# Two buffers for the query and key rows of the first stage, and a new order of its steps

## The chip, the cores and the metric

One Trainium2 chip, one NeuronCore. The metric is the device time of one execution in microseconds; the median of several runs counts. All kernels here work in float32 but for the rows named as BF16 below.

## What is computed

The input x has 16 samples of 512 tokens with 64 channels of two signals. Cut to what matters:

```python
def _attn(q, k, v, scale):                       # four of these, head width 8 for q and k
    w = jax.nn.softmax(jnp.einsum('bld,bmd->blm', q, k) / scale, axis=-1)
    return jnp.einsum('blm,bmd->bld', w, v)
h = concat([inter_ecg + alpha * intra_ecg, inter_pcg + gamma * intra_pcg], -1)     # 16 x 512 x 128
z = layernorm(h)
embs = relu(z @ We1 + be1) @ We2 + be2
K, Q = split(relu(z @ Wk1 + bk1) @ Wk2 + bk2)
h = h + softmax(Q @ K.T) @ embs
z = layernorm(h)                                  # 8192 tokens
probs = softmax(z @ Wr, axis=0)                   # per expert over all tokens, 8 experts
# each expert takes its 1024 best tokens: gelu(z @ W1 + b1) @ W2 + b2, weighted, added to h
```

The change lies in the first stage, which makes h and the table of z and router logits. The selection of the tokens and the experts come behind it and are not touched.

## The kernel before

The kernel has three blocks. The first runs over the 16 samples; the second finds the 1024 tokens of each expert; the third gathers, computes and scatters them. The first block is the stage of the change. It has no scheduler: for every engine a table (`ORDER_TEXT`, lines 55 to 80) writes out the order of named steps in one *turn*. A word such as `P1.4@2` means: part 4 of step P1, for the sample whose number is the turn's plus 2. So one turn works on several samples at once. `run_all` (L399) runs the table for the turns -3 to 17; the turns 4 to 11 are a loop of the program, the others are written out. `BANK_TEXT` gives every matmul step its banks of PSUM: 4 and 5 are the two double banks `scores`, 0 and 1 are `tmisc`, 2 and 3 `mmisc`. A step of TensorE waits (in `slots`, L960) until the last user of its bank has been read, and for its inputs.

The steps, with the engine and the line of the profile:

- A_K, A_Q (PE L996): projections of a sample's rows into the stacked key and query rows. ScalarE's PART1 (L625, L627), VectorE's REST (L747) and ScalarE's PART2 (L636) split them into BF16 parts; GpSimd's STACK (L552) adds the parts into `q_st` (k = 0, 1) and `k_st` (k = 2, 3).
- P1.0 to P1.7 (PE L1025): scores of one sample, query on partitions, two matmuls of 64 rows each; VectorE's MAX (L755) takes the row maxima. SPLIT (DVE L767 to L774), NM (PE L1032), NM_CP (ACT L658) and the transfer AUG (SP L483) put the negative maxima as six more rows into `q_st`.
- P2.0 to P2.7 (PE L1042): the same scores with key on partitions and the maxima subtracted; ScalarE's EXP (L667) makes `pT`, GpSimd's SUM (L565, L574) adds it up.
- V, V_CP (PE L1013, ACT L650): values. PV, PV_CP (PE L1067, ACT L677): weighted values. DEN, DEN_CP, DEN_T, RDEN: the softmax sums (PE L1052, ACT L673, PE L919, DVE L779). OT (PE L919), NORM (DVE L788), ADD (DVE L800): the result h of the first attention.
- M_STAT, M_RSTD, M_XN (DVE L806 to L812, POOL L582 and L585, DVE L817): layernorm. M_XNT, M_XNT_CP (PE L919, ACT L683): its transpose. M_HIDK, M_HIDE (PE L1086) with their ReLU on ScalarE (L689, L697), M_KQ (PE L1098), M_KT, M_QT (DVE L841, L850), M_E, M_E_B (PE L1107, DVE L857), M_S1, M_MAX, M_EXP (PE L1118, DVE L865, ACT L706), M_TR, M_TR_CP (PE L919, ACT L713), M_PV (PE L1132), M_H2 (DVE L880): the second attention.
- M_STAT2, M_RSTD2, M_XN2 (DVE L817, tile `row`), M_ROW, M_ROW_CP, M_LG, M_LG_CP, M_LGT, M_LGT_CP: second layernorm and router logits. STORE_ROW (SP L517, L525) and STORE_H (SP L491) write them out, LOAD_X (SP L474) loads a sample's rows once A_K and V of the sample before have read `xT`.

`q_st` and `k_st` are single buffers. So the wait of STACK decides when the next sample can begin, in `stack` (L541):

```python
if exists(t):
    pool.wait_ge(s_full, linear(full_count, per_turn["S"], "P2", LAST_P2, t, 1))
```

that is, STACK of sample t waits for the last P2 of sample t - 1, and P1 of sample t can only follow in the table.

Of the kernel before, what the change touches and what calls it, by code (L numbers as in the profile page):

```python
# [62 lines left out]
EXP.4@1 M_HIDK_R.1 EXP.6@1 PART2.3@2 PART1.0@2 M_HIDE_R.0 M_HIDE_R.1 PART2.2@2 M_ROW_CP@-1
PART2.0@2 EXP.5@1 M_LG_CP@-1 EXP.7@1 M_EXP.0 PART2.1@2 M_EXP.2 M_EXP.3 PV_CP.0@1 M_EXP.1
PV_CP.1@1 V_CP.0@2 V_CP.1@2 M_TR_CP.2 DEN_CP@1 M_TR_CP.3 M_TR_CP.1 M_TR_CP.0 NM_CP@2 EXP.0@2
PART1.3@3 EXP.2@2 PART1.2@3 PART1.1@3 M_XNT_CP@1 EXP.3@2 EXP.1@2 M_HIDK_R.0@1
# [72 lines left out]
def build(nc, A, out):  # L139
# [4 lines left out]
    with ctx:  # L144
# [468 lines left out]
        def _(act):  # L613
# [107 lines left out]
            def m_lg_copy(m, k):  # L721
# [8 lines left out]
                "EXP": exp, "M_HIDK_R": m_hidk_relu, "PART2": part2_cast, "PART1": part,  # L730
                "M_HIDE_R": m_hide_relu, "M_ROW_CP": m_row_copy, "M_LG_CP": m_lg_copy,
                "M_EXP": m_exp, "PV_CP": pv_copy, "V_CP": v_copy, "M_TR_CP": m_tr_copy,
                "DEN_CP": den_copy, "NM_CP": nm_copy, "M_XNT_CP": m_xnt_copy})

        @block.vector
        def _(dve):
# [161 lines left out]
            def m_lgt_copy(m, k):  # L898
# [8 lines left out]
                "REST": rest_sub, "M_STAT2": m_stat2, "M_XN2": m_xn2, "M_KT": m_kT,  # L907
                "M_QT": m_qT, "M_E_B": m_e_bias, "M_MAX": m_max, "MAX": maxima,
                "M_LGT_CP": m_lgt_copy, "SPLIT": split, "RDEN": rden_, "NORM": normalise_o,
                "ADD": add_heads, "M_STAT": m_stat, "M_H2": m_h2, "M_XN": m_xn})  # L910

        @block.tensor
        def _(pe):
# [122 lines left out]
            def p2(t, k):  # L1036
# [3 lines left out]
                for h in range(2):  # L1040
                    r = slice(64 * h, 64 * h + 64)
                    last = nc.tensor.matmul(  # L1042
                        ps[:, h, :], k_st[r, int(p == h), kc * P:(kc + 1) * P],
                        q_st[r, p, :], start=True, stop=True)
# [685 lines left out]
```

## Time and profile before

| what | us |
|---|---|
| median of 3 runs (961.59 to 964.9) | 963.8 |
| the profiled execution | 966.91 |
| span of its instructions | 964.9 |
| TensorE busy in the span | 788.9 (82%) |
| VectorE, ScalarE, GpSimd busy | 588.1, 457.7, 517.8 |
| mean granted clock of TensorE | 0.874 |

The span is what the trace covers; the execution's own time is 2 us longer. The first stage takes the first 640 us of it, 16 samples through the pipeline of turns; the rest is selection and experts. Shares over the whole span mix stages with different limits, so the first stage is read by itself. In rows of the timeline, equal instructions that follow each other stand as one row with their count; a float32 matmul counts twice. An idle time in brackets is that of the engine before the row, with what ended it. A mean over one group mixes all its uses.

### The profile page before, as it was taken

The numbers are of one execution on the slowest core, as the hardware profiler recorded it, in microseconds if no ns is written. First come the engines' busy times: TensorE is split into PE (matmuls) and PEld (weight loads), VectorE is DVE, ScalarE is ACT, GpSimd is POOL, SyncE is SP. The second block draws the span as 40 slices with busy tenths as digits, with TensorE's granted clock in tenths as the row PEclk, the third lists the DMA queues.
The fourth block names the chain that finished last, engine by engine and source line by source line (L and its number), as shares of the span: only waits on it lengthen the run. The fifth ranks groups of instructions, "written<-read, shape, count | busy, mean of one in ns | idle before, by whom it ended". The sixth has DMA issues, their size and how long they took to land. (4 is left out here: it accounts for less than half of the span.)

```text
span 964.9 us, 15090 instructions
## 1 busy us (share of the span) xinstructions
PE 788.9 (82%) x4624; PEld 461.8 (48%) x4624; DVE 588.1 (61%) x1326; ACT 457.7 (47%) x758; POOL 517.8 (54%) x440
## 2 busy tenths in 40 slices
...
DMA packets 48267, 29.58 MB, mean 31 GB/s; under 512 B 10332, under 2 KB 43868, under 8 KB 48220
## 3 DMA queue, kind: packets, MB, share of 16 engines
...
q8 instruction: 26, 0.43, 0.2%
q14 instruction: 21, 0.17, 0.1%
...
## 5 line engine op out<-in xcount | busy, mean ns | idle before, releaser
L755 DVE TENSOR_REDUCE nmax<-scores 128x2 f32<-128x1024 f32 x128 | 151.4, 1218 | 18.8 <-PE scores L1025 17.4
L667 ACT ACTIVATE pT<-scores 128x1024 f32<-128x1024 f32 x128 | 129.8, 1038 | 62.8 <-PE scores L1042 61.7
L574 POOL TENSOR_TENSOR p_sum<-p_sum,pT 128x1024 f32<-128x1024 f32 x64 | 150.9, 2357 | 6.5 <-POOL p_sum L574 5.7
L1532 POOL DMA_INDIRECT out<-y,idx x64 | 101.8, 1591 | 45.1 <-DVE y L1611 20.8
L1524 POOL DMA_INDIRECT g_sb<-table_scratch,idx x64 | 65.3, 1020 | 92.3 <-issue 89.2
L582 POOL TENSOR_SCALAR rstd<-var 128x4 f32<-128x4 f32 x32 | 6.2, 193 | 192.8 <-DVE var L812 192.8
L565 POOL TENSOR_TENSOR p_sum<-pT 128x1024 f32<-128x1024 f32 x32 | 75.4, 2358 | 56.6 <-ACT pT L667 54.6
L1579 ACT ACTIVATE hT<-scores,b 128x512 f32<-128x512 f32 x64 | 42.8, 688 | 75.6 <-PE scores L1657 75.5
L1667 PE MATMUL tmisc<-w,hT 128*128 128x128 f32 x512 | 69.8, 303 | 2.3 <-ACT hT L1579 2.3
L1667 PEld LDWEIGHTS tmisc<-w,hT 128*128 128x128 f32 x512 | 69.1, 221 | 3.1 <-ACT hT L1579 2.6
L817 DVE TENSOR_SCALAR row<-h,mv,rstd 128x128 f32<-128x128 f32 x64 | 51.2, 859 | 26.0 <-POOL rstd L585 18.6
L1132 PE MATMUL tmisc<-e_sb,p2T 128*128 128x128 f32 x512 | 63.8, 285 | 0.8 <-ACT p2T L713 0.8
L1657 PE MATMUL scores<-gT,w 128*128 128x512 f32 x128 | 62.1, 631 | 1.7 <-DVE gT L1593 0.9
L1132 PEld LDWEIGHTS tmisc<-e_sb,p2T 128*128 128x128 f32 x512 | 60.9, 199 | 2.1 <-issue 1.1
L1086 PE MATMUL mmisc<-xnT,w_in 128*128 128x512 f32 x96 | 53.8, 673 | 8.3 <-ACT xnT L683 8.3
L1067 PE MATMUL tmisc<-pT,v_sb 128*64 128x512 f32 x256 | 59.9, 611 | 0.0
L1042 PE MATMUL scores<-q_st,k_st 64*128 64x512 bf16 x256 | 50.8, 395 | 10.7 <-DMA q_st<-nm_T 5.1
L1067 PE MATMUL mmisc<-pT,v_sb 128*64 128x512 f32 x256 | 58.5, 598 | 0.0
L1025 PE MATMUL scores<-k_st,q_st 64*128 64x512 bf16 x256 | 46.3, 400 | 12.4 <-POOL q_st L552 9.4
L552 POOL TENSOR_TENSOR k_st<-rest,part 128x512 bf16<-128x512 f32 x32 | 36.4, 1157 | 30.7 <-PE scores L1042 20.5
L1042 PEld LDWEIGHTS scores<-q_st,k_st 64*128 64x128 bf16 x256 | 12.7, 94 | 78.9 <-issue 59.2
L706 ACT ACTIVATE probs<-mmisc,nmax 128x512 f32<-128x512 f32 x48 | 33.0, 688 | 34.3 <-DVE nmax L865 34.3
...
## 6 DMA issues: line engine op xcount, KB each, us to landing
...
g_sb<-table_scratch,idx POOLq DMA_INDIRECT x64, 2.5
out<-y,idx POOLq DMA_INDIRECT x64, 3.3
...
```

Of the source, the lines that this page charges most:

```text
L565: nc.gpsimd.tensor_tensor(p_sum[:, 2 * p:2 * p + 2, :], pT[:, 0, 2 * p:2 * p + 2, :], pT[:, 1, 2 * p:2 * p + 2, :], ALU.add).then_inc(sum_ ...
L574: nc.gpsimd.tensor_tensor(p_sum[:, 2 * p:2 * p + 2, :], p_sum[:, 2 * p:2 * p + 2, :], pT[:, kc, 2 * p:2 * p + 2, :], ALU.add).then_inc(sum ...
L667: nc.scalar.activation(pT[:, kc, 2 * p:2 * p + 2, :], s_ps[BANKS["P2", k][0] - 4][:, :, :], ACT.Exp, scale=SC_T).then_inc(p_ok, 1)
L755: nc.vector.tensor_reduce(nmax[:, at:at + 2], s_ps[BANKS["P1", k][0] - 4][:, :, :], AX.X, ALU.max, negate=True).then_inc(max_ok, 1)
L1042: last = nc.tensor.matmul(ps[:, h, :], k_st[r, int(p == h), kc * P:(kc + 1) * P], q_st[r, p, :], start=True, stop=True)
L1067: last = nc.tensor.matmul(ps[h * C:(h + 1) * C, :], v_sb[:, kc, a, :], pT[:, kc, a, :], start=kc == 0, stop=kc == NC - 1)
L1086: nc.tensor.matmul(ps[:, :], w_in[:, j * P:(j + 1) * P], xnT[:, :], start=True, stop=True).then_inc(one_full, 1)
L1132: last = nc.tensor.matmul(ps[:, q * DM:(q + 1) * DM], p2T[:, kc, q * P:(q + 1) * P], e_sb[:, kc, :], start=kc == 0, stop=kc == NC - 1)
L1524: nc.gpsimd.indirect_dma_start(out=g_sb[:, n % NB, j, :], out_offset=None, in_=tab_d[:, :], in_offset=bass.IndirectOffsetOnAxis(ap=idx[:, ...
L1532: nc.gpsimd.indirect_dma_start(out=out_rows, out_offset=bass.IndirectOffsetOnAxis(ap=idx[:, n // NT, n % NT, j:j + 1], axis=0), in_=y[n % ...
L1657: nc.tensor.matmul(s_ps[f // 2][:, f % 2, :], w1[s][:, f * P:(f + 1) * P], gT[u][:, :], start=True, stop=True).then_inc(f_full, 1)
L1667: last = nc.tensor.matmul(t_ps[u][:, j * P:(j + 1) * P], hT[u][:, f, j * P:(j + 1) * P], w2[s][:, f, :], start=f == 0, stop=f == NF - 1)
```

## The change

`q_st` and `k_st` become two buffers each, chosen by the sample's parity, so that STACK of a sample waits for the last P2 of the sample two before. Since the parity must be known when the code is written, the loop's body now holds two turns and runs four times. All five order tables and the table of banks are new; the steps themselves are the same.

```diff
@@ ORDER_TEXT, BANK_TEXT
-A_K@2 P2.2@1 P2.1@1 A_Q@2 M_XNT P2.3@1 M_HIDK.0 M_HIDK.1 P2.4@1 M_HIDE.1 P2.6@1 M_HIDE.0 P2.5@1
...
+P2.1@1 P2.6@1 M_HIDK.1 M_HIDK.0 M_HIDE.1 M_HIDE.0 M_KQ P2.3@1 P2.5@1 M_ROW@-1 M_E.0 M_E.1
...
-STORE_ROW@-2 LOAD_X@3 STORE_H@-1 AUG@2
+STORE_H@-2 STORE_ROW@-2 AUG@1 LOAD_X@3
...
-M_LG=1 M_LGT=0 M_PV=1 M_ROW=1 M_S1.0=3,2 M_S1.1=3,0 M_TR.0=3 M_TR.1=0 M_TR.2=1 M_TR.3=2 M_XNT=3
+M_LG=0 M_LGT=0 M_PV=0 M_ROW=0 M_S1.0=1,2 M_S1.1=3,0 M_TR.0=2 M_TR.1=1 M_TR.2=0 M_TR.3=3 M_XNT=3
...
-        q_st = sb("q_st", [P, 2, L], BF16)
-        k_st = sb("k_st", [P, 2, L], BF16)
+        q_st = sb("q_st", [P, 2, 2, L], BF16)
+        k_st = sb("k_st", [P, 2, 2, L], BF16)
...
+        LOOP_END -= (LOOP_END - LOOP_FIRST) % 2
...
-        now = {"off": 0}
+        now = {"off": 0, "second": 0}
+
+        def buf(t):
+
+            return (t if isinstance(t, int) else LOOP_FIRST + now["off"] + now["second"]) % 2
...
-            with eng.Fori(LOOP_FIRST, LOOP_END) as i:
-                turn(i)
+            with eng.Fori(LOOP_FIRST, LOOP_END, 2) as i:
+                for second in range(2):
+                    now["second"] = second
+                    turn(i + second)
...
-                sp.dma_start(q_st[MAX_ROW:MAX_ROW + 6, :, :]
+                sp.dma_start(q_st[MAX_ROW:MAX_ROW + 6, buf(t), :, :]
...
-                if exists(t):
-
-                    pool.wait_ge(s_full, linear(full_count, per_turn["S"], "P2", LAST_P2, t, 1))
+                if exists(t, 2):
+
+                    pool.wait_ge(s_full, linear(full_count, per_turn["S"], "P2", LAST_P2, t, 2))
                     own_wait()
-                dst = q_st[:, k, :] if k < 2 else k_st[:, k - 2, :]
+                dst = (q_st if k < 2 else k_st)[:, buf(t), k % 2, :]
...
-                    last = nc.tensor.matmul(ps[:, h, :], q_st[r, p, qc * P:(qc + 1) * P],
-                                            k_st[r, int(p == h), :], start=True, stop=True)
+                    last = nc.tensor.matmul(ps[:, h, :], q_st[r, buf(t), p, qc * P:(qc + 1) * P],
+                                            k_st[r, buf(t), int(p == h), :], start=True, stop=True)
```

P2 changes in the same way. The new lines stand some 7 further down (P1 is L1032, P2 L1049).

How the tables move the work is seen in the built programs. First TensorE, in the middle of a turn, from M_KQ (`hid,w_kq`) on. `q_st,k_st` is P2, `k_st,q_st` is P1, `w_e2,hid` M_E, `kT,qT` M_S1, `rowT` M_LG, `lgT` M_LGT. Before:

```order
L1098 MATMUL mmisc0<-hid,w_kq 128x512 x2
L1042 MATMUL scores0<-q_st,k_st 128x512 x2
L919 MATMUL tmisc1<-ident_sb,row 128x128 x4
L1107 MATMUL mmisc1<-w_e2,hid 128x128 x4
L1145 MATMUL tmisc1<-rowT,w_r 32x128 x4
L1107 MATMUL tmisc0<-w_e2,hid 128x128 x4
L1118 MATMUL mmisc1<-kT,qT 128x512
L1118 MATMUL mmisc0<-kT,qT 128x512
L1152 MATMUL tmisc0<-ident_sb,lgT 128x128
L1025 MATMUL scores1<-k_st,q_st 128x512 x2
L1025 MATMUL scores0<-k_st,q_st 128x512 x2
L1067 MATMUL tmisc1<-pT,v_sb 64x512 x8
```

and now:

```order
L1105 MATMUL tmisc1<-hid,w_kq 128x512 x2
L1049 MATMUL scores0<-q_st,k_st 128x512 x2
L1049 MATMUL scores1<-q_st,k_st 128x512 x2
L926 MATMUL tmisc0<-ident_sb,row 128x128 x4
L1114 MATMUL mmisc0<-w_e2,hid 128x128 x4
L1114 MATMUL mmisc1<-w_e2,hid 128x128 x4
L1152 MATMUL tmisc0<-rowT,w_r 32x128 x4
L1032 MATMUL scores0<-k_st,q_st 128x512 x2
L1049 MATMUL scores1<-q_st,k_st 128x512 x2
L1159 MATMUL tmisc0<-ident_sb,lgT 128x128
L1125 MATMUL tmisc1<-kT,qT 128x512
L1125 MATMUL mmisc0<-kT,qT 128x512
```

Before, all P2 of a sample stand ahead of the first P1 of the next; now they stand mixed and in runs.

Second, TensorE at the end of a turn, from the softmax sums (`den`, DEN_T) over NM (`nm_st`) and M_PV (`p2T`) on. Before:

```order
L919 MATMUL tmisc1<-ident_sb,den 128x128 x4
L919 MATMUL tmisc0<-ident_sb,oT 128x128 x4
L919 MATMUL mmisc0<-ident_sb,oT 128x128 x4
L1032 MATMUL mmisc1<-identb,nm_st 48x128
L1132 MATMUL tmisc1<-e_sb,p2T 128x128 x16
L1042 MATMUL scores0<-q_st,k_st 128x512 x2
L996 MATMUL mmisc0<-xT,w_stack 128x512
L996 MATMUL mmisc1<-xT,w_stack 128x512
L1042 MATMUL scores1<-q_st,k_st 128x512 x2
L1042 MATMUL scores0<-q_st,k_st 128x512 x2
```

and now:

```order
L926 MATMUL mmisc1<-ident_sb,den 128x128 x4
L1039 MATMUL tmisc1<-identb,nm_st 48x128
L926 MATMUL mmisc0<-ident_sb,oT 128x128 x4
L926 MATMUL tmisc0<-ident_sb,probs2 128x128 x4
L926 MATMUL tmisc1<-ident_sb,probs2 128x128 x4
L1003 MATMUL mmisc1<-xT,w_stack 128x512
L1003 MATMUL mmisc0<-xT,w_stack 128x512
L1049 MATMUL scores0<-q_st,k_st 128x512 x2
L1049 MATMUL scores1<-q_st,k_st 128x512 x2
L1139 MATMUL tmisc0<-e_sb,p2T 128x128 x16
L926 MATMUL mmisc1<-ident_sb,xn 128x128 x4
L1003 MATMUL mmisc0<-xT,w_stack 128x512
```

NM now has one OT, two M_TR and A_K between it and the first P2 of its sample, and no M_PV; M_PV, M_XNT (`xn`) and A_Q follow.

Third, VectorE at the end of a turn, from the statistics of the first layernorm on. Before:

```order
L806 BN_STATS stats<-h_sb 128x6 x4
L810 BN_AGGR mv<-stats 128x2 x4
L812 COPY var<-mv 128x4
L871 RECIPROCAL rden2<-den2 128x4
L880 SCALAR_TENSOR_TENSOR h2<-tmisc1,rden2,h_res 128x128 x4
L817 TENSOR_SCALAR xn<-h_sb,mv,rstd 128x128 x4
L747 SCALAR_TENSOR_TENSOR rest<-part1,coef_sb,mmisc1 128x512
```

and now:

```order
L813 BN_STATS stats<-h_sb 128x6 x4
L817 BN_AGGR mv<-stats 128x2 x4
L819 COPY var<-mv 128x4
L754 SCALAR_TENSOR_TENSOR rest<-part1,coef_sb,mmisc0 128x512
L754 SCALAR_TENSOR_TENSOR rest<-part1,coef_sb,mmisc1 128x512
L824 TENSOR_SCALAR xn<-h_sb,mv,rstd 128x128 x4
L878 RECIPROCAL rden2<-den2 128x4
L887 SCALAR_TENSOR_TENSOR h2<-tmisc0,rden2,h_res 128x128 x4
```

M_XN (`xn`) has moved ahead of M_H2 (`h2`), and two REST ahead of M_XN.

## Rows read from the trace of the kernel before

**Rows 1.** Busy time by engine, one loop turn; us, PE PEld DVE ACT POOL, PEclk, DMA

```profile
351.80:388.00 36.20, 34.99 (x214) 17.65 (x212) 29.18 (x63) 23.72 (x41) 21.55 (x16) 1.00 0.08 24
```

**Rows 2.** Timeline of PE, one loop turn: start us, length us, line, out<-in, count [idle]

```profile
351.79 1.02 PE L996 MATMUL mmisc<-xT,w_stack 64*128 64x512 f32 x4
352.65 0.90 PE L1042 MATMUL scores<-q_st,k_st 64*128 64x512 bf16 x4
353.38 1.09 PE L996 MATMUL tmisc<-xT,w_stack 64*128 64x512 f32 x4
354.69 0.66 PE L919 MATMUL mmisc<-ident_sb,xn 128*128 128x128 f32 x4 [0.22 <-DVE rest L747]
355.28 0.39 PE L1042 MATMUL scores<-q_st,k_st 64*128 64x512 bf16 x2
356.19 1.98 PE L1086 MATMUL mmisc<-xnT,w_in 128*128 128x512 f32 x4 [0.52 <-ACT xnT L683]
358.11 0.39 PE L1042 MATMUL scores<-q_st,k_st 64*128 64x512 bf16 x2
358.42 1.12 PE L1086 MATMUL tmisc<-xnT,w_in 128*128 128x512 f32 x2
...
363.10 0.39 PE L1042 MATMUL scores<-q_st,k_st 64*128 64x512 bf16 x2
363.80 0.66 PE L919 MATMUL tmisc<-ident_sb,row 128*128 128x128 f32 x4 [0.32 <-DVE rest L747]
...
368.15 0.61 PE L1025 MATMUL scores<-k_st,q_st 64*128 64x512 bf16 x4
368.68 3.66 PE L1067 MATMUL tmisc<-pT,v_sb 128*64 128x512 f32 x16
...
382.27 0.60 PE L919 MATMUL tmisc<-ident_sb,den 128*128 128x128 f32 x4
...
383.98 3.84 PE L1132 MATMUL tmisc<-e_sb,p2T 128*128 128x128 f32 x32
```

**Rows 3.** Timeline of PE: NM of samples 1 and 15, and P2 of sample 1

```profile
58.31 0.24 PE L1032 MATMUL mmisc<-identb,nm_st 128*48 128x128 bf16 x1 [0.52 <-DVE nm_st L774]
61.05 0.39 PE L1042 MATMUL scores<-q_st,k_st 64*128 64x512 bf16 x2 [2.50 <-DMA q_st<-nm_T]
...
564.27 0.24 PE L1032 MATMUL mmisc<-identb,nm_st 128*48 128x128 bf16 x1
```

**Rows 4.** Costliest groups: busy us, mean ns of one, idle before

```profile
L755 DVE TENSOR_REDUCE nmax<-scores 128x2 f32<-128x1024 f32 x128 | 151.4, 1218 | 18.8 <-PE scores L1025 17.4
...
L667 ACT ACTIVATE pT<-scores 128x1024 f32<-128x1024 f32 x128 | 129.8, 1038 | 62.8 <-PE scores L1042 61.7
...
L552 POOL TENSOR_TENSOR k_st<-rest,part 128x512 bf16<-128x512 f32 x32 | 36.4, 1157 | 30.7 <-PE scores L1042 20.5
```

**Rows 5.** Timelines of DVE (four rows) and POOL (last row), same turn

```profile
352.88 1.10 DVE L817 TENSOR_SCALAR xn<-h_sb,mv,rstd 128x128 f32<-128x128 f32 x4
...
359.65 3.44 DVE L817 TENSOR_SCALAR row<-h,mv,rstd 128x128 f32<-128x128 f32 x4 [1.52 <-POOL rstd L585]
...
383.16 0.26 DVE L779 RECIPROCAL rden<-tmisc 128x16 f32<-128x16 f32 x1
...
383.55 0.69 DVE L788 TENSOR_TENSOR o_n<-tmisc,rden 128x512 f32<-128x512 f32 x1
...
359.59 2.35 POOL L565 TENSOR_TENSOR p_sum<-pT 128x1024 f32<-128x1024 f32 x1
```

**Rows 6.** Timeline of PE, end of the first stage

```profile
603.63 0.66 PE L919 MATMUL mmisc<-ident_sb,xn 128*128 128x128 f32 x4 [2.26 <-DVE xn L817]
604.96 2.83 PE L1086 MATMUL mmisc<-xnT,w_in 128*128 128x512 f32 x4 [0.68 <-ACT xnT L683]
...
618.20 0.66 PE L1118 MATMUL mmisc<-kT,qT 64*128 64x512 f32 x1 [1.54 <-ACT probs L706]
```

**Rows 7.** DMA queue of instructions: packets, MB, share of 16 engines

```profile
q8 instruction: 26, 0.43, 0.2%
```

More of the change, by code:

```diff
@@ L56 @@
     "pe": """
-A_K@2 P2.2@1 P2.1@1 A_Q@2 M_XNT P2.3@1 M_HIDK.0 M_HIDK.1 P2.4@1 M_HIDE.1 P2.6@1 M_HIDE.0 P2.5@1
-M_KQ P2.7@1 M_ROW@-1 M_E.1 M_LG@-1 M_E.0 M_S1.0 M_LGT@-1 P1.4@2 P1.6@2 PV.0@1 P1.0@2 P1.2@2
-M_S1.1 PV.1@1 P1.3@2 M_TR.2 P1.5@2 V@2 P1.1@2 DEN@1 P1.7@2 M_TR.3 M_TR.1 M_TR.0 DEN_T@1 OT.1@1
-OT.0@1 NM@2 M_PV P2.0@2
+P2.1@1 P2.6@1 M_HIDK.1 M_HIDK.0 M_HIDE.1 M_HIDE.0 M_KQ P2.3@1 P2.5@1 M_ROW@-1 M_E.0 M_E.1
+M_LG@-1 P1.6@2 P2.4@1 M_LGT@-1 M_S1.0 P2.7@1 P1.0@2 M_S1.1 P1.2@2 P1.5@2 PV.0@1 P1.3@2 P1.4@2
+PV.1@1 P1.1@2 P1.7@2 M_TR.3 V@2 DEN@1 M_TR.0 OT.0@1 DEN_T@1 NM@2 OT.1@1 M_TR.2 M_TR.1 A_K@3
+P2.0@2 P2.2@2 M_PV M_XNT@1 A_Q@3
 """,
     "act": """
[L63 to L66, printed above, removed]
+EXP.7 M_EXP.2@-1 M_EXP.1@-1 M_EXP.3@-1 M_EXP.0@-1 PV_CP.0 PV_CP.1 M_TR_CP.3@-1 V_CP.0@1 V_CP.1@1
+DEN_CP M_TR_CP.0@-1 NM_CP@1 M_TR_CP.2@-1 M_TR_CP.1@-1 PART1.3@2 PART1.2@2 PART2.3@2 EXP.0@1
+EXP.2@1 PART2.2@2 M_XNT_CP PART1.0@2 PART1.1@2 EXP.6@1 M_HIDK_R.1 M_HIDK_R.0 EXP.1@1 M_HIDE_R.1
+M_HIDE_R.0 PART2.0@2 EXP.3@1 M_ROW_CP@-1 EXP.5@1 M_LG_CP@-1 PART2.1@2 EXP.4@1
 """,
     "dve": """
-REST.2@2 REST.1@2 M_STAT2@-1 M_XN2@-1 REST.0@2 M_KT M_QT M_E_B.1 M_E_B.0 M_MAX.0 MAX.6@2 M_MAX.2
-M_LGT_CP@-1 MAX.4@2 M_MAX.3 MAX.0@2 M_MAX.1 MAX.2@2 MAX.3@2 MAX.5@2 MAX.1@2 MAX.7@2 SPLIT@2
-RDEN@1 NORM.1@1 NORM.0@1 ADD.1@1 ADD.0@1 M_STAT@1 M_H2 M_XN@1 REST.3@3
+M_STAT2@-1 REST.0@2 REST.1@2 M_XN2@-1 M_KT M_QT M_E_B.0 M_E_B.1 MAX.6@2 M_LGT_CP@-1 M_MAX.2
+MAX.0@2 M_MAX.1 M_MAX.3 MAX.2@2 MAX.5@2 M_MAX.0 MAX.3@2 MAX.4@2 MAX.1@2 MAX.7@2 SPLIT@2 RDEN@1
+NORM.0@1 NORM.1@1 ADD.0@1 ADD.1@1 M_STAT@1 REST.3@3 REST.2@3 M_XN@1 M_H2
 """,
     "pool": """
-SUM.2@1 M_HRES STACK.3@2 STACK.2@2 STACK.0@2 SUM.1@1 STACK.1@2 SUM.3@1 M_RSTD@1 SUM.0@2 M_RSTD2
+STACK.2@1 STACK.0@1 SUM.2 STACK.1@1 SUM.1 SUM.3 M_HRES@-1 M_RSTD STACK.3@2 SUM.0@1 M_RSTD2@-1
 """,
     "sp": """
-STORE_ROW@-2 LOAD_X@3 STORE_H@-1 AUG@2
+STORE_H@-2 STORE_ROW@-2 AUG@1 LOAD_X@3
 """,
```

26 lines of the change are left out of this document (13 added, 13 removed).

## The prediction

> **What bounds the kernel now.** I read three views, in this order. First, the busy time in one turn of the loop [rows 1]: TensorE is busy 34.99 of 36.20 us at the full granted clock (2.4 GHz), VectorE 29.18, ScalarE 23.72, GpSimd 21.55. A faster step on another engine buys nothing by itself; only TensorE's own queue can become shorter. Second, TensorE's timeline of that turn [rows 2]: the reader is to see three marked idle times (0.22, 0.52, 0.32) and, in the start-to-start spacing, what a step costs by its neighbours. Third, the pace: the steps NM of sample 1 and of sample 15 start at 58.31 and 564.27 [rows 3], so 14 turns take 505.96, or 36.14 each. What follows the first stage is not touched.
>
> **The change, part by part.** All lengths are us; a step's cost is the spacing to the next start, a handover to another engine about 0.05 to 0.15.
>
> *1. Waits that go.* Four places in the turn are longer than the step itself [rows 2]. Two P2 pairs from 352.65 take 0.73 where two P1 pairs take 0.53 (368.15 to 368.68), and 0.44 when a pair follows that uses the same half-array layout: 0.29. A_Q takes 1.31 where A_K takes 0.86: 0.36 once the layout change of part 2 is off. P2 at 355.28 takes 0.91 and P2 at 363.10 takes 0.70, where the same pair at 358.11 takes 0.31: 0.60 and 0.39. Together 1.64. The releasers named are VectorE's REST and ScalarE's copy xnT, both of them late because P2, A and M_XNT share a few microseconds with EXP, PART1 and REST. The new order puts other steps there, so these waits go as such. Old queue without waits: 36.14 - 1.64 = 34.5.
>
> *2. Layout changes.* P1, P2, A, V and M_S1 use half of the array's rows per matmul, the rest all rows. A pair that precedes an all-row step costs 0.31; a pair before another half-row step costs 0.22 (368.15: 0.53 for both kinds). One hidden step just after a pair lasts 1.12 (358.42) where two in a row last 1.98 (356.19), so the first pays about 0.10 more. One excursion costs about 0.19. The old turn makes 12 of them, the new one 8 (two batches of P steps can stand together, since P1 of a sample no longer has to wait for the last P2 of the one before): 4 x 0.19 = 0.75. New queue without waits: 33.75. Bounds: 0.4 (only the pairs' share) and 1.0.
>
> *3. The second buffer itself.* No instruction is added on any engine but address arithmetic; STACK stays at four additions of 1.157 [rows 4]. It permits P1.6 before P2.4 and P2.7. By itself it is worth nothing: GpSimd is idle over 14 us of a turn [rows 1].
>
> *4. New waits,* laid out by hand from V along the new order.
> (a) M_TR.2 takes the bank of OT.0, which NORM.0 must have read. From the start of DEN_T: 0.60 to its end, RDEN 0.26, NORM 0.69 [rows 2, 5], with handovers 1.78; TensorE arrives after DEN_T, NM and one OT, about 1.15 (the old four steps from 382.27 to 383.98 take 1.71, less one OT of about 0.5 and its layout change). Wait 0.63; A_K and all later steps stand behind it.
> (b) P2.0 needs the landing of AUG. Shortest seen: 2.74 from NM to P2 (58.31 to 61.05, ended by that DMA) [rows 3]. New distance: OT.1, the waiting M_TR.2, M_TR.1, A_K: 3.04. Cost 0; the cover is 0.3 thick, and it is the wait (a) that makes it.
> (c) M_XNT of the next sample now stands behind M_PV and needs M_XN. Laid out, M_XN ends 0.7 before M_PV if its four operations take 1.10 [rows 5], and 0.4 after it if STACK.3, which ScalarE's PART2.3 releases at that moment, comes between. The trace has such a meeting: M_XN2 took 3.44, not 1.1, with its start beside a 2.35 addition on GpSimd [rows 5]. So between 0 and 0.4, nearer the clash: 0.26. Behind M_XNT stand A_Q, P2 and the hidden layer. The Trainium skill's "SBUF — State Buffer" (SBUF: two separate sides) says that VectorE and GpSimd share one port pair as an exclusive lock and that the loser blocks for the whole instruction; by that rule alone the wait would be the full 0.4, and the sum 2 us longer. Rows 5 agree with it for M_XN2.
> (d) P and score banks: P1.0 waits for EXP.4, P1.2 for EXP.7, P1.5 for MAX.0. With 1.038 for EXP and 1.218 for MAX [rows 4], a pair's 0.39 and the handovers, the readers need 1.7, 1.6 and 1.8 from the pair that fills the bank; TensorE offers 1.63, 1.38 and 1.56. Waits 0.07, 0.25, 0.24.
> (e) Costed at 0, with the cover: HIDE.1 takes REST.0's bank and starts 0.2 after it is free; DEN needs SUM.3, which ends 1.8 ahead; M_ROW needs M_XN2, 1.8 ahead even if STACK.2 delays it. If (c) grows by more than 0.2, HIDE.1 is late next, through M_H2, M_STAT2 and REST.0 on VectorE.
> Sum 1.45. I add 0.2 for waits that a hand layout misses (registers in the loop's waits, SP). New turn: 33.75 + 1.45 + 0.2 = 35.4, against 36.14: 0.74 x 14 = **-10.4**. Bounds of one turn: 34.6 (no clash, half the bank waits) and 36.5.
>
> *5. The loop* now runs four passes of two turns. Branches halve; priced at 0, because each engine but TensorE has over 6 us of idle time a turn to cover one, and TensorE's sequencer runs ahead of its matmuls; see the rivals.
>
> *6. Before sample 1's NM.* Four P1 steps, not two, stand ahead of PV.0, so that the eight maxima (8 x 1.218 less overlap) end earlier: my layout has NM of sample 1 at 56.4, not 58.31: **-1.9** (bounds 0 and -3). LOAD_X of sample 1 now waits for a V that stands behind all P1, which costs nothing, as its A_K still starts earlier in my layout than it did (28.0, against after the first P2).
>
> *7. After sample 15's NM.* M_XN moves ahead of M_H2, so the idle 2.26 before the last M_XNT goes; with it the slow hidden steps that follow the idle (2.83 against the 1.98 of rows 2); M_S1.1 no longer shares a bank with M_S1.0, so its 1.54 wait for ScalarE goes [rows 2, 6]. Against that, PV.0 of the last sample shares a bank with M_S1.0 and has no P1 work ahead: about 1.3. Net 2.26 + 0.85 + 1.54 - 1.3 = **-3.3** (bounds 0 and -6).
>
> **Sum:** 10.4 + 1.9 + 3.3 = 15.6. The profiled execution took 966.9, so 951.3; it lies 3.1 above the median 963.8 of the runs shown, so the forecast for a median is **948**.
>
> **Rivals.**
> - *AUG comes late (slower).* SP now issues STORE_H, both stores of STORE_ROW and LOAD_X between V and AUG, in one burst; before, two stores came after AUG. P2.0 stands ahead of M_PV in TensorE's queue where M_PV covered it before (383.98 and the P2 behind it). For: the cover in 4(b) is 0.3 thick. Against: the landing depends on the queue only if the transfers wait for each other. If one more flight of 2.74 is added, the wait is 2.4 a turn and the time 948 + 34 = 982. It decides from 1.1 a turn, where 14 x 1.1 eats the whole sum: NM to P2 above 4.1.
> - *The doubled loop body is fetched again in each pass.* Before, one queue carried 26 packets of instructions in the whole execution, 0.2% of 16 engines' span [rows 7], which is 0.002 x 16 x 964.9 / 26 = 1.2 a packet, so its loop body was not fetched eight times. With twice the body that may end: three returns, each a packet and a flight of about 2, on the engine that bounds: 3 x 3.2 = 10, time 958. The Trainium skill's "Runtime: NRT & Kernel Launch" (Instruction fetch mechanics) speaks against long loops in this way: a taken branch to a target outside the resident pages stalls for a fetch. No run here shows whether two turns still fit.
> - *The waits only move.* The turn stays at 36.1, since PE's new neighbours wait as long as the old ones; only parts 6 and 7 are left: 958. With 0.4 more a turn the change is a zero: 964. That the order does not bite at all (STACK kept back by something else) gives the same 964.
> - *Fewer waits than laid out:* turn 34.6, time 938.
>
> **How the numbers follow.** Forecast (941 to 955) 0.50; fewer waits, 938, 0.10; refetch or moved waits, near 958, 0.17; zero, 961 to 967, 0.11; slower 0.12, with 982 as its price. 0.3%, 2.9 us, is about what a measurement of this kernel can tell from no change. Faster 0.50 + 0.10 + 0.17 = 0.77, same 0.11, slower 0.12. Range 938 to 965: from the case of fewer waits to the zero, leaving out most of the slower case and the lower edge.
>
> **What would show it.** Right: NM to NM near 35.4; TensorE idle before M_TR.2 on VectorE's NORM; before M_XNT on M_XN, with a M_XN longer than 1.1; small idles at P1.0, P1.2, P1.5; P2.0 not ended by the DMA; last M_XNT right behind M_PV. Wrong: P2.0 waiting for nm_T each turn; gaps after each second turn with new instruction packets; a turn over 36.

## The result, and the profile after

The changed kernel took 952.96 us (median of 4 runs, 952.34 to 954.92) against 964.35 for the kernel before on the same chip: a ratio of 0.989, with a 95% interval of 0.9864 to 0.9916. It is faster by 1.1%, and 5 us slower than the forecast of 948. Those 5 us hide misses that are larger and partly cancel. The profiled execution took 954.92, with a span of 953.1.

The pace of the loop comes first. These are the busy times of one loop turn, in the order of [rows 1], and NM of samples 1, 3, 10, 11 and 15 on TensorE's timeline:

```profile
351.09:386.25 35.16, 34.32 (x212) 17.55 (x211) 28.85 (x63) 24.11 (x41) 21.61 (x15) 1.00 0.09 26
```

```profile
58.79 0.24 PE L1039 MATMUL tmisc<-identb,nm_st 128*48 128x128 bf16 x1
...
131.04 0.24 PE L1039 MATMUL tmisc<-identb,nm_st 128*48 128x128 bf16 x1
...
386.25 0.24 PE L1039 MATMUL tmisc<-identb,nm_st 128*48 128x128 bf16 x1
...
421.24 0.24 PE L1039 MATMUL tmisc<-identb,nm_st 128*48 128x128 bf16 x1
...
561.20 0.24 PE L1039 MATMUL tmisc<-identb,nm_st 128*48 128x128 bf16 x1
```

A loop turn takes 35.0 to 35.2, as 386.25 to 421.24, where it took 36.19 before. But from NM of sample 1 to NM of sample 15 there are 502.41 us, only 3.55 less than in [rows 3]. One turn, from NM of sample 3 at 131.04, took 45.16, where it was 35.91 before; the other thirteen gained 12.8. TensorE's timeline there, and SyncE's issues:

```profile
133.27 1.13 PE L1003 MATMUL mmisc<-xT,w_stack 64*128 64x512 f32 x4
142.08 1.03 PE L1049 MATMUL scores<-q_st,k_st 64*128 64x512 bf16 x4 [7.68 <-DMA q_st<-nm_T]
143.04 6.04 PE L1139 MATMUL tmisc<-e_sb,p2T 128*128 128x128 f32 x32
```

```profile
129.23 0.40 SPq L498 DMA_DIRECT2D out<-h  x1
129.68 0.50 SPq L506 DMA_DIRECT2D group_sb<-in_group  x1
...
135.69 2.80 SPq L439 DMA_DIRECT2D b<-in_b  x2
138.66 0.38 SPq L524 DMA_DIRECT2D table_scratch<-row  x1
139.17 0.43 SPq L532 DMA_DIRECT2D logits_scratch<-lgT  x1
139.72 0.76 SPq L490 DMA_DIRECT2D q_st<-nm_T  x1
```

SyncE issues fourteen loads for the later stages, once, in STORE_ROW of sample 0. In the old order AUG of sample 3 stood ahead of that; in the new one it stands behind, so it left at 139.72, 8.7 after the NM that it belongs to. P2.0 waited 7.68, and then TensorE ran slower. The granted clock, the third number from the end of each row of busy times, shows how:

```profile
134.00:142.00 8.00, 0.40 (x2) 0.00 (x0) 4.56 (x14) 2.00 (x4) 2.36 (x3) 0.72 0.76 190
142.00:145.00 3.00, 2.92 (x13) 2.17 (x14) 0.00 (x0) 2.27 (x3) 0.06 (x1) 0.50 0.06 15
145.00:149.00 4.00, 4.00 (x26) 4.00 (x26) 0.00 (x0) 0.28 (x1) 2.29 (x1) 0.66 0.00 0
149.00:152.00 3.00, 3.00 (x16) 1.37 (x15) 2.81 (x14) 1.96 (x4) 0.12 (x1) 1.00 0.01 3
```

From 142 to 145 it is 0.50, the lower level of 1.2 GHz, after TensorE had been busy for 0.40 of the 8.00 us before. M_PV took 6.04 where it takes 3.84 at full clock (2.20 lost), and the two P2 pairs 0.43 more: 7.68 + 2.20 + 0.43 = 10.3, which is the excess of that turn (45.16 less the 34.80 that the turns on either side of it take).

A regular turn from the same NM at 386.25 on, with TensorE's new waits (answering to [rows 2]):

```profile
386.42 0.66 PE L926 MATMUL mmisc<-ident_sb,oT 128*128 128x128 f32 x4
387.48 1.09 PE L926 MATMUL tmisc<-ident_sb,probs 128*128 128x128 f32 x8 [0.41 <-DVE o_n L795]
388.51 1.13 PE L1003 MATMUL mmisc<-xT,w_stack 64*128 64x512 f32 x4
389.47 0.60 PE L1049 MATMUL scores<-q_st,k_st 64*128 64x512 bf16 x4
390.00 3.84 PE L1139 MATMUL tmisc<-e_sb,p2T 128*128 128x128 f32 x32
393.97 0.65 PE L926 MATMUL mmisc<-ident_sb,xn 128*128 128x128 f32 x4
...
399.61 1.88 PE L1105 MATMUL tmisc<-hid,w_kq 128*128 128x512 f32 x4
```

M_TR.2 waits 0.41 for VectorE's NORM; M_XNT starts 0.13 after the modelled end of M_PV; P2.0 starts 3.22 after NM, with no wait for the DMA marked on it. Ahead of M_XNT, VectorE and GpSimd (answering to [rows 5]):

```profile
391.84 2.00 DVE L824 TENSOR_SCALAR xn<-h_sb,mv,rstd 128x128 f32<-128x128 f32 x4
```

```profile
392.34 1.16 POOL L559 TENSOR_TENSOR k_st<-rest,part 128x512 bf16<-128x512 f32 x1 [0.62 <-ACT part L643]
```

M_XN took 2.00, not 1.10, with STACK.3 beside it. The end of the first stage, answering to [rows 6]:

```profile
600.47 0.60 PE L926 MATMUL mmisc<-ident_sb,xn 128*128 128x128 f32 x4
601.75 1.13 PE L1093 MATMUL mmisc<-xnT,w_in 128*128 128x512 f32 x2 [0.68 <-ACT xnT L690]
...
618.91 3.81 PE L1139 MATMUL tmisc<-e_sb,p2T 128*128 128x128 f32 x32 [0.77 <-ACT p2T L720]
```

The waits of 2.26 and 1.54 are gone. The first stage's last step on TensorE ends at 631.42, 8.15 earlier than before. What follows was 3.65 shorter as well (321.7 against 325.3), but that is not the change's: over the twelve profiles of this case it is 321.2 to 321.8 nine times and 324.2 to 325.3 three times, two kernels with the old order have 321.2 and 321.5, and two with the new order are among the three long ones. In all three long ones TensorE's granted clock is 0.60 in one stretch of the experts, against 0.73 there in the changed kernel (758 to 775 before, 750 to 765 after). Why less is granted there stays open. In the first stage alone the change gained 8.15.

### The profile page after: what moved, and what is told of

The parts are those of the page before. It is cut to its first block and busy times, and to the rows that moved or that the text cites. A ratio compares the mean times of both kernels' runs of the same rounds, so it can differ in the third digit from the quotient of the medians.

```text
span 953.1 us, 14967 instructions
## 1 busy us (share of the span) xinstructions
PE 778.0 (82%) x4624; PEld 459.9 (48%) x4624; DVE 581.3 (61%) x1326; ACT 464.3 (49%) x758; POOL 519.7 (55%) x440
## 5 line engine op out<-in xcount | busy, mean ns | idle before, releaser
L559 POOL TENSOR_TENSOR q_st<-rest,part 128x512 bf16<-128x512 f32 x32 | 37.1, 1160 | 46.3 <-PE scores L1049 23.8
L1032 PE MATMUL scores<-k_st,q_st 64*128 64x512 bf16 x256 | 47.1, 403 | 11.1 <-POOL q_st L559 4.8
L1049 PE MATMUL scores<-q_st,k_st 64*128 64x512 bf16 x256 | 43.7, 397 | 12.8 <-DMA q_st<-nm_T 8.1
L754 DVE SCALAR_TENSOR_TENSOR rest<-part,coef_sb,mmisc 128x512 f32<-128x512 bf16 x48 | 34.4, 745 | 27.3 <-ACT part L634 17.8
L1093 PE MATMUL mmisc<-xnT,w_in 128*128 128x512 f32 x96 | 49.5, 626 | 0.8 <-ACT xnT L690 0.7
L1003 PE MATMUL mmisc<-xT,w_stack 64*128 64x512 f32 x96 | 39.8, 702 | 11.4 <-DMA w_v<-in_w_v 4.8
```

Source lines behind the costliest of these rows:

```text
L559: nc.gpsimd.tensor_tensor(dst, rest[:, k, :], part2[:, k, :], ALU.add)\
L1093: nc.tensor.matmul(ps[:, :], w_in[:, j * P:(j + 1) * P], xnT[:, :], start=True, stop=True).then_inc(one_full, 1)
```

## The experiments

**1. The burst behind AUG.**

```diff
 def aug(t, k):
...
                              nm_T[:, :]).then_inc(aug_in, 16)
+                if isinstance(t, int) and t == 3:
+                    load_later_parts()
...
 def store_row(m, k):
-                if isinstance(m, int) and m == 0:
-                    load_later_parts()
```

> The changed kernel with one thing moved: the 14 loads for the later parts (constants and the weights of two experts) are issued on SyncE behind AUG of sample 3 instead of ahead of STORE_ROW of sample 0, which stands ahead of AUG. My theory: the one turn of 45.16 us (NM of sample 3 at 131.04, NM of sample 4 at 176.19) is long because those issues, 129.68 to 138.5, keep AUG of sample 3 waiting in SyncE's queue; P2.0 then waits 7.68 and the clock is lower for a while after. So that turn becomes about 35.0, NM of sample 3 to P2.0 falls from 11.04 to about 3.2, and the time falls by about 10: near 942.7. Rival 1: the transfers themselves hold AUG's transfer or the loads of the turn up, wherever they are issued; then a wait of several us moves to A_K of sample 5 or to AUG of sample 4, and the time stays within 3 us of 953. Rival 2: the low clock of that turn has another cause; then 3 to 4 us stay and the time is near 946.

Measured: 944.36 us, ratio 0.9789 (0.9761 to 0.9818). The turn from NM of sample 3 now takes 35.05, and AUG is issued at 131.61. In TensorE's timeline P2.0 follows NM (at 130.98) after 3.19, and M_PV runs at full clock:

```profile
134.17 0.60 PE L1049 MATMUL scores<-q_st,k_st 64*128 64x512 bf16 x4
134.70 3.84 PE L1139 MATMUL tmisc<-e_sb,p2T 128*128 128x128 f32 x32
```

The first stage ends 9.5 earlier. The turn gives 10.1 back. One other turn, from NM of sample 5, takes 35.42 where it took 34.92: there SyncE's issue of the store ahead of AUG took 1.09 instead of 0.35, and P2.0 waited 0.46. This comes and goes among the later kernels and was not explained. It was the place of the issues in SyncE's order, not the transfers; both rivals fall.

**2. The buffers without the order.** The changed kernel with the old tables of orders and banks:

```diff
     "pe": """
-P2.1@1 P2.6@1 M_HIDK.1 M_HIDK.0 M_HIDE.1 M_HIDE.0 M_KQ P2.3@1 P2.5@1 M_ROW@-1 M_E.0 M_E.1
...
+A_K@2 P2.2@1 P2.1@1 A_Q@2 M_XNT P2.3@1 M_HIDK.0 M_HIDK.1 P2.4@1 M_HIDE.1 P2.6@1 M_HIDE.0 P2.5@1
...
```

> The kernel before with the two buffers for the query and key rows and the loop of two turns a pass, but with its old order and old banks on all engines. My theory: the buffer alone is worth nothing, since GpSimd is idle 14 us a turn and no step of TensorE waits for STACK in the old order: within 0.3% of the kernel before (964), NM to NM near 36.1. The loop of two turns costs nothing either. Rival: the second buffer lets STACK run earlier and takes part of the gain by itself: a turn below 35.9 and a time at or under 960. Another rival: the doubled loop costs time that the new order hides: 966 or more.

Measured: 974.31, ratio 1.0114 (1.0089 to 1.0139). My theory fell: the buffers alone cost 11 us in the medians. A written-out turn took 36.77 (35.91 before), a loop turn 37.0. (In the profiled run, at 969.22 the shortest of its eight, the fourteen turns are 9.1 longer and what follows NM of sample 15 in the first stage is 2.5 shorter.) This is a loop turn on VectorE, GpSimd and TensorE:

```profile
363.55 4.29 DVE L824 TENSOR_SCALAR row<-h,mv,rstd 128x128 f32<-128x128 f32 x4 [1.53 <-POOL rstd L592]
```

```profile
363.48 2.35 POOL L572 TENSOR_TENSOR p_sum<-pT 128x1024 f32<-128x1024 f32 x1
365.77 0.61 POOL L607 COPY h_res<-h_sb 128x512 f32<-128x512 f32 x1
366.35 1.15 POOL L559 TENSOR_TENSOR k_st<-rest,part 128x512 bf16<-128x512 f32 x1
```

```profile
368.55 0.66 PE L926 MATMUL tmisc<-ident_sb,row 128*128 128x128 f32 x4 [1.18 <-DVE rest L754]
```

Here M_XN2 takes 4.29, not the 3.44 of [rows 5], and M_ROW waits 1.18 where it waited 0.32 [rows 2]. The four operations of M_XN2 end, one by one, at 365.92, 366.47, 367.58 and 367.83; those of GpSimd at 365.83, 366.38 and 367.50. Each of the first three stands until the one of GpSimd that it met is over. With one buffer STACK.3 had to wait for TensorE's last P2, and so came after M_XN2; with two it comes 1.2 to 1.4 earlier in the turn, into the middle of it.

**3. Two buffers with the old wait.** The kernel of experiment 2 with one wait put back:

```diff
-                if exists(t, 2):
+                if exists(t):
...
-                    pool.wait_ge(s_full, linear(full_count, per_turn["S"], "P2", LAST_P2, t, 2))
+                    pool.wait_ge(s_full, linear(full_count, per_turn["S"], "P2", LAST_P2, t, 1))
```

> The kernel of e2_buffers_only (two buffers, loop of two turns, old order) with one wait put back: STACK waits for the last P2 of the sample just before, as with one buffer. The new theory, from that run's trace: there STACK.3 ran 1.42 earlier in the turn, beside VectorE's M_XN2, which came out later by 0.86, and M_ROW with all behind it on TensorE 0.86 later a turn; so the old wait kept GpSimd out of VectorE's way, and with it back the turn is 36.15 and the time within 0.3% of the kernel before, 961 to 967. Rival: the buffer's addresses or the loop of two turns cost the 0.86 (other banks of SBUF, longer bodies); then the turn stays near 36.95 and the time near 974.

Measured: 961.9, ratio 0.9969 (0.9949 to 0.999); loop turns 36.09 and 36.19, M_XN2 3.44. So neither the addresses nor the loop of two turns costs anything, and the 0.86 a turn came with the earlier STACK: M_XN2 was 0.85 longer with it (4.29 against 3.44).

**4. STACK.3 behind SUM.0.** From here on every kernel starts from that of experiment 1 (944.36, loop turns 35.0 and 35.17).

```diff
-STACK.2@1 STACK.0@1 SUM.2 STACK.1@1 SUM.1 SUM.3 M_HRES@-1 M_RSTD STACK.3@2 SUM.0@1 M_RSTD2@-1
+STACK.2@1 STACK.0@1 SUM.2 STACK.1@1 SUM.1 SUM.3 M_HRES@-1 M_RSTD SUM.0@1 STACK.3@2 M_RSTD2@-1
```

> The kernel of e1_burst_later with one pair of steps swapped on GpSimd: STACK.3 behind SUM.0 instead of ahead of it, so that no long operation of GpSimd runs beside M_XN. My theory: M_XN takes 2.00 us instead of 1.10 because of STACK.3, and the 0.13 of idle before M_XNT comes from that; then M_XN falls to about 1.1, the 0.13 goes, and the turn becomes 0.1 to 0.15 shorter: 34.9, time 1.5 to 2 us under e1_burst_later. Rival: M_XN is 2.00 long by itself in this place, or SUM.0 takes STACK.3's part, and nothing moves. Second rival: the later STACK.3 delays M_RSTD2 and M_XN2, and the turn becomes longer.

Measured: 948.63, ratio 0.9838 (0.981 to 0.9866). Half of the theory holds: M_XN falls to 1.11 and M_XNT starts 0.31 earlier after NM (7.48, not 7.79). But the loop's turn grows to 35.6. VectorE and GpSimd:

```profile
346.52 1.11 DVE L824 TENSOR_SCALAR xn<-h_sb,mv,rstd 128x128 f32<-128x128 f32 x4
...
351.42 0.95 DVE L819 COPY var<-mv 128x4 f32<-128x4 f32 x1
```

```profile
351.19 1.16 POOL L559 TENSOR_TENSOR k_st<-rest,part 128x512 bf16<-128x512 f32 x1
```

STACK.3 now meets the small copy in M_STAT2, 0.17 long elsewhere: it ends at 352.37, 0.02 after STACK.3. REST.0 stands behind it, and M_HIDE.1 needs REST.0's bank: it waits 0.69 for it. In the written-out turns the copy is just ahead of STACK.3, and the turn is 34.68.

**5. One step more ahead of the bank wait.** First TensorE's row, then ScalarE's.

```diff
-PV.1@1 P1.1@2 P1.7@2 M_TR.3 V@2 DEN@1 M_TR.0 OT.0@1 DEN_T@1 NM@2 OT.1@1 M_TR.2 M_TR.1 A_K@3
+PV.1@1 P1.1@2 P1.7@2 M_TR.3 V@2 DEN@1 M_TR.0 OT.0@1 DEN_T@1 NM@2 OT.1@1 M_TR.1 M_TR.2 A_K@3
...
-DEN_CP M_TR_CP.0@-1 NM_CP@1 M_TR_CP.2@-1 M_TR_CP.1@-1 PART1.3@2 PART1.2@2 PART2.3@2 EXP.0@1
+DEN_CP M_TR_CP.0@-1 NM_CP@1 M_TR_CP.1@-1 M_TR_CP.2@-1 PART1.3@2 PART1.2@2 PART2.3@2 EXP.0@1
```

> The kernel of e1_burst_later with M_TR.1 ahead of M_TR.2 on TensorE and its copies swapped in the same way on ScalarE, so that TensorE does one more step before it needs the bank that NORM.0 reads. My theory: the 0.41 of idle before M_TR.2 is the wait for that bank and goes; NM to P2.0 falls from 3.2 to about 2.8, just over the shortest landing of AUG seen (2.74), so P2.0 does not yet wait or waits under 0.1: a turn 0.3 to 0.4 shorter, 34.65, and a time 4 to 5.5 us under e1_burst_later. Rival: AUG is next: the idle reappears before P2.0, ended by the DMA to q_st, and the turn stays within 0.1 of 35.05. Second rival: the gain goes to the wait before M_XNT, since M_XN is late already (0.13 idle): M_XNT's idle grows to about 0.5 and the turn stays at 35.

Measured: 946.2, ratio 0.9813 (0.9784 to 0.9843), not to be told from experiment 1; loop turns 35.03 and 35.12. Both rivals hold, the first in one turn of two. The wait before M_TR.2 goes, and A_K starts 0.39 earlier in the turn shown below, but P2.0 only 0.12 (3.16 after NM, with AUG issued 1.01 after NM), and M_XNT 0.04, since M_XN ends where it did. In the other turn of each pass AUG is issued 0.70 after NM, P2.0 starts at 2.86, 0.36 earlier than in experiment 1, and M_XNT still no earlier (7.76). That AUG holds P2.0 in the turn shown is read from these starts: its row has no mark for it, but the same turn one pass earlier has (0.18, at 272.81).

```profile
342.89 0.61 PE L1049 MATMUL scores<-q_st,k_st 64*128 64x512 bf16 x4
343.43 3.84 PE L1139 MATMUL tmisc<-e_sb,p2T 128*128 128x128 f32 x32
347.48 0.65 PE L926 MATMUL mmisc<-ident_sb,xn 128*128 128x128 f32 x4 [0.22 <-DVE xn L824]
```

**6. One excursion to half rows more.**

```diff
-P2.1@1 P2.6@1 M_HIDK.1 M_HIDK.0 M_HIDE.1 M_HIDE.0 M_KQ P2.3@1 P2.5@1 M_ROW@-1 M_E.0 M_E.1
+P2.1@1 P2.6@1 M_HIDK.1 M_HIDK.0 M_HIDE.1 M_HIDE.0 P2.3@1 M_KQ P2.5@1 M_ROW@-1 M_E.0 M_E.1
```

> The kernel of e1_burst_later with P2.3 ahead of M_KQ on TensorE instead of behind it, beside P2.5: one more batch of half-row steps between full-row steps a turn, nothing else. My theory: one such excursion costs about 0.19 us on TensorE, so the loop's turn becomes 35.28 instead of 35.09 and the time 2 to 3 us longer than e1_burst_later (947). Rival: the layout change costs nothing, and the eight instead of twelve excursions had no part in the gain: the turn stays within 0.03 of 35.09. Second rival: M_KQ comes later and its users with it, so the turn grows by 0.4 or more.

Measured: 949.0, ratio 0.9857 (0.9815 to 0.9898); loop turns 35.30 and 35.47, 0.30 more each. In the timeline M_KQ is 1.98 long (1.88 in the rows of after), a pair alone takes 0.32 to the next start, and P2.3 starts 0.96 after M_HIDE.0 where M_KQ starts 0.86 after it: 0.10 on entering, 0.10 on leaving, 0.10 on the step behind. I had left out the entering.

```profile
356.49 0.39 PE L1049 MATMUL scores<-q_st,k_st 64*128 64x512 bf16 x2
356.81 1.98 PE L1105 MATMUL tmisc<-hid,w_kq 128*128 128x512 f32 x4
358.73 0.39 PE L1049 MATMUL scores<-q_st,k_st 64*128 64x512 bf16 x2
```

**7. STACK.3 a little later, by ScalarE's order.**

```diff
-DEN_CP M_TR_CP.0@-1 NM_CP@1 M_TR_CP.2@-1 M_TR_CP.1@-1 PART1.3@2 PART1.2@2 PART2.3@2 EXP.0@1
+DEN_CP M_TR_CP.0@-1 NM_CP@1 M_TR_CP.2@-1 M_TR_CP.1@-1 PART1.3@2 PART1.2@2 EXP.0@1 PART2.3@2
```

> The kernel of e1_burst_later with EXP.0 ahead of PART2.3 on ScalarE, so that STACK.3 starts about 0.6 later, behind M_XN instead of beside it, but well before the small copy var in M_STAT2 that it met in e3_no_clash. My theory: an operation of GpSimd holds up those of VectorE's that read and write only SBUF with a scalar or a copy, one at a time until it ends. Then M_XN falls from 2.03 to 1.11, M_XNT starts 0.3 earlier (7.5 after NM instead of 7.8), M_STAT2 stays 1.5, and REST.0 becomes the bound for HIDE.1's bank: a turn 0.1 to 0.2 shorter (34.95), time 1.5 to 3 us under e1_burst_later. Rival: STACK.3 meets another operation again and the turn is longer, 35.3 to 35.6, as in e3_no_clash. Second rival: REST.0 holds HIDE.1 at the same place, and the turn stays at 35.09.

Measured: 942.63, ratio 0.9784 (0.9753 to 0.9816); loop turns 34.85 and 35.02, 0.15 shorter. M_XN is 1.11 long, STACK.3 comes behind it, M_XNT starts 7.48 after NM, and M_HIDE.1 then stands 0.2 for REST.0. The time is within the scatter of experiment 1; the trace carries the verdict.

```profile
344.43 1.11 DVE L824 TENSOR_SCALAR xn<-h_sb,mv,rstd 128x128 f32<-128x128 f32 x4
```

```profile
345.52 1.17 POOL L559 TENSOR_TENSOR k_st<-rest,part 128x512 bf16<-128x512 f32 x1 [1.24 <-ACT part L643]
```

**8 to 10. All of it.** Experiment 8 adds to 7 the swap of 5 and these two, on VectorE and on GpSimd:

```diff
-M_STAT2@-1 REST.0@2 REST.1@2 M_XN2@-1 M_KT M_QT M_E_B.0 M_E_B.1 MAX.6@2 M_LGT_CP@-1 M_MAX.2
+REST.0@2 M_STAT2@-1 REST.1@2 M_XN2@-1 M_KT M_QT M_E_B.0 M_E_B.1 MAX.6@2 M_LGT_CP@-1 M_MAX.2
...
-STACK.2@1 STACK.0@1 SUM.2 STACK.1@1 SUM.1 SUM.3 M_HRES@-1 M_RSTD STACK.3@2 SUM.0@1 M_RSTD2@-1
+STACK.0@1 SUM.2 STACK.1@1 SUM.1 SUM.3 M_HRES@-1 M_RSTD STACK.3@2 STACK.2@2 SUM.0@1 M_RSTD2@-1
```

Experiment 9 takes the swap of 5 out again; 10 has it, with PART2.3 behind EXP.2 as well.

> The kernel of e6_exp0_first with M_TR.1 ahead of M_TR.2 and its copies (as in e4_bank_wait), REST.0 ahead of M_STAT2 on VectorE, and STACK.2 straight behind STACK.3 on GpSimd, so that M_XN2 too finds GpSimd quiet. My theory: the 0.36 at M_XNT goes through to the turn, since HIDE.1's bank is free in time, and 0.12 of the bank wait before M_TR.2; P2.0 still waits about 0.3 for AUG. Turn 34.6, time 6 to 7 us under e1_burst_later: 938. Rival: M_STAT2, M_RSTD2 and M_XN2, all later by about 1.2, hold up M_ROW: the turn stays at 35.0 or above. Second rival: what is gained is lost to another meeting of GpSimd and VectorE.

> The kernel of e7_all with M_TR.2 and M_TR.1 put back in their order (on TensorE and ScalarE). In e7_all that swap brought PART2.3 0.4 earlier, so STACK.3 came at 6.31 after NM and met M_XN again (1.98 long). My theory: without it STACK.3 starts at about 6.7, M_XN is 1.11, M_XN2 1.12, and M_HIDE.1 does not wait for REST.0: a loop's turn of 34.75 (35.09 in e1_burst_later less 0.36), time 4 to 5 us under e1_burst_later: 940. Rival: M_STAT2, which comes 1.5 later, makes M_ROW or another step wait and the turn is 35.0.

> The kernel of e7_all with PART2.3 behind EXP.2 too on ScalarE, so that STACK.3 starts near 7.2 to 7.4, behind M_XN even with the earlier M_TR steps. My theory: M_XN 1.11, M_XN2 1.12, P2.0 waits 0.3 for AUG; a loop's turn of 34.6 to 34.65, time 6 us under e1_burst_later: 938. Rival: the later STACK.3 and SUM.0 push into the copy var of M_STAT2 or delay M_RSTD2, and the turn is 34.9 or more.

Measured: 944.21, ratio 0.9792 (0.976 to 0.9824), loop turns 34.93 and 34.97 for 8; 939.05, ratio 0.9744 (0.9722 to 0.9765), turns 34.61 and 34.70 for 9; 935.23, ratio 0.9711 (0.9687 to 0.9735), turns 34.28 and 34.60 for 10. In 8 the swap brought PART2.3 forward, STACK.3 came 6.31 after NM, and M_XN was 1.98 again: the second rival. In 9 and 10 both M_XN and M_XN2 find GpSimd quiet, and 9 came out as expected. 10 is the fastest of all, some 17 us under the changed kernel (1.8% of the kernel before). VectorE, and two loop turns:

```profile
341.54 1.12 DVE L824 TENSOR_SCALAR xn<-h_sb,mv,rstd 128x128 f32<-128x128 f32 x4 [0.16 <-POOL rstd L592]
...
349.53 1.11 DVE L824 TENSOR_SCALAR row<-h,mv,rstd 128x128 f32<-128x128 f32 x4 [0.76 <-POOL rstd L592]
```

```profile
301.68:335.96 34.28, 34.18 (x211) 17.67 (x210) 27.25 (x63) 24.03 (x41) 21.57 (x15) 1.00 0.09 25
335.96:370.56 34.60, 34.28 (x211) 17.53 (x211) 27.17 (x63) 24.09 (x41) 21.55 (x15) 1.00 0.09 28
```

VectorE's busy time fell from 28.85 to 27.2 with no instruction less: the 1.6 was standing. These three kernels change several things at once, and what each is worth by itself was not separated. The two turns of 10 differ by AUG again: P2.0 starts 2.86 after NM in the first row and 3.17 in the second.

## Why the prediction was right and wrong

The direction was right, and the regular turn came out 0.2 to 0.4 shorter than forecast. One step of part 4 failed, and parts 6 and 7 were off in opposite senses. That the total is only 5 us low is in part luck: in the first stage, where the change lies, the profiles show 8.15 gained against a sum of 15.6, and 3.65 of the rest came from behind it.

- **Part 4(b), the step that failed.** AUG was costed at 0 in every turn. I listed what the burst of stores puts ahead of AUG in a regular turn, and did not count the fourteen loads that STORE_ROW of sample 0 carries past it once. The rival "AUG comes late" named the right mechanism and the right queue, but asked for a price in each turn. Its price was 10.3, paid once; experiment 1 gives 8.6 of it back in the medians and 9.5 in the first stage. Over the whole execution, P2 waited for this DMA only twice (7.68, and 0.37 once at the end). The cover in a regular turn, 0.3 by my layout, differs between the two turns of a pass. It is 0.12 in the first, where AUG leaves 0.31 later (P2.0 starts 3.28 after NM, and held by AUG, in experiment 5, 3.16), and at least 0.36 in the second (3.22, and 2.86 in experiment 5 without being held).
- **Parts 1 to 4, the turn.** Predicted 35.4, measured 35.0 to 35.17. Laid side by side step by step (the turn that follows NM of sample 9, before and in experiment 1, whose regular turns are the changed kernel's), 36.19 and 35.17, the turn lost 1.60 of idle time (1.64 of waits predicted) and has 1.08 of new idle (1.45 predicted, and 0.2 for what a layout misses). What is left, 36.19 - 1.60 + 1.08 - 35.17 = 0.50, I put down to the layout changes (predicted 0.75; bounds 0.4 and 1.0); this is an estimate from the starts, and the busy times of the two turns, with their modelled ends, differ by 0.67 (34.99 and 34.32). Experiment 6 gives 0.30 for one excursion between hidden steps; beside PV one shows only 0.08, on its last pair (0.31 to the next start, not 0.23). 0.50 for four lies between. The bank wait (a) came out at 0.41 behind the modelled end of OT.1, and at 0.48 and 0.57 in the starts of M_TR.2 against experiment 5 (predicted 0.63); of the waits (d), each turn has one, 0.06 at P1.2 or 0.20 at P1.5 (predicted 0.25 and 0.24), and none at P1.0.
- **Part 4(c)** was right in its mechanism and nearly in its size: 0.26 predicted, 0.31 given back to M_XNT by experiment 7, between my figure and the upper bound of 0.4. The Trainium skill's "SBUF — State Buffer" (Who interferes with whom) says that of VectorE's operations a copy or a tensor-scalar can take, in some of its modes, the port pair shared with GpSimd, and that an operation with at most one SBUF input outside those modes does not contend. The trace agrees with both: the operations that stood were xn, row and the copy var, each until 0.02 to 0.09 after the end of GpSimd's; the four that write h from PSUM, 394.18 to 395.31 in the changed kernel, ran beside a SUM of 2.35 at 0.35 each. The last cover in 4(e), M_HIDE.1 on REST.0 through M_STAT2, was the next to fail in experiments 4 and 7, as written there.
- **Part 3, "by itself it is worth nothing".** Wrong for the old order: there the buffers cost 11 us (experiment 2). I argued from GpSimd's idle time, and did not ask when its operations would run, and beside what. The wait that the buffer removed had been keeping STACK.3 away from M_XN2.
- **Part 5, the doubled loop** is not fetched again. In the four turns from 281 to 421 the queue of instructions carried one packet, before 290:

```profile
q8 instruction: 1, 0.02, 0.1%
```

  From 290 to 510, through the last three of the four passes, this queue carried none, and a second one (q14) a single packet. The rival falls. The Trainium skill's "Runtime: NRT & Kernel Launch" (Instruction fetch mechanics) describes a stall for a fetch at a taken branch to a target outside the resident pages; no run here shows one. What a return does cost shows on SyncE, where LOAD_X is the last step of a turn and STORE_H the first:

```profile
348.97 0.38 SPq L481 DMA_DIRECT2D xT<-in_x  x1
350.17 0.40 SPq L498 DMA_DIRECT2D out<-h  x1
...
384.14 0.37 SPq L481 DMA_DIRECT2D xT<-in_x  x1
384.87 0.40 SPq L498 DMA_DIRECT2D out<-h  x1
```

  It is 1.20 from one issue to the next where the return lies between them, and 0.73 inside a pass; AUG then leaves 1.01 after NM instead of 0.70. In the changed kernel P2.0 comes later than that anyway. In experiment 10 it does not, and its turns of 34.60 and 34.28 differ by just this.
- **Part 6, the head.** Predicted -1.9, measured +0.48: NM of sample 1 at 58.79. My layout took TensorE at full clock; there it idles between the P steps, and PV.0 took 5.50 instead of 3.65, at a mean granted clock of 0.66, which is 1.85 of the 2.4 missed (it took 5.11 in the kernel before, too). Over the kernels with this head, PV.0 of 5.50, 5.46, 5.09 and 4.62 goes with NM at 58.79, 58.80, 58.23 and 58.10. Where the other half microsecond went was not tried.
- **Part 7, the tail.** Predicted -3.3, measured -5.08. The idle 2.26 before the last M_XNT went, but M_XNT starts 39.27 after NM, where it was 39.36: PV.0's wait of 0.97 (1.3 predicted) and new waits of 0.65 before M_TR.2 and 0.82 before M_PV took its place. The hidden steps behind it gave 1.69 (5.23 before, 3.54 now), not 0.85. The 1.54 went, but gave only 0.7 up to the last M_PV, as M_TR now waits 2.27 for ScalarE where it waited 0.84. The surplus is clock: the last M_PV took 6.35 before, at a granted clock of 0.58, and 3.81 now, at 1.00 (2.54). I took no row for that step.

Sum in the profiled spans: +0.5 (head) - 12.8 (thirteen turns) + 9.3 (one turn) - 5.1 (tail) - 3.7 (what follows, not the change's) = -11.8; the forecast had -1.9, -10.4 for the turns and -3.3, together -15.6. The head and the turns missed by 9.3, and the tail and what follows, 1.8 and 3.7 better than forecast, hid more than half of it.
